# Result loads issued early, the transposes of the results started two units later, and the powers of the statistics spread over the units

### What is the reference?

```python
def reference(x, ctx_1024, mask_SxS2_ff0, g_xattn, g_ffn, up, down, perm):
    # x: 16 x 224 x 2048, ctx: 16 x 750 x 512, up: 16 x 128 x 512, down: 16 x 512 x 128, all float32
    x = x + tanh(g_xattn) * attention(layernorm(x), ctx, ctx, mask)      # 32 heads of 64, 8 heads of keys
    # feed-forward: columns permuted, then 16 small MLPs of 128 -> 512 -> 128, then permuted back
    t = layernorm(x).reshape(3584, 2048)[:, perm].reshape(3584, 16, 128)
    t = einsum('bhd,hdm->bhm', t, up)
    t = gelu(t, approximate=False)
    t = einsum('bhm,hmd->bhd', t, down)
    t = t.reshape(3584, 2048)[:, argsort(perm)]
    return x + tanh(g_ffn) * t.reshape(16, 224, 2048)
```

### Which lines change?

Three things move in the feed-forward stage. The two loads of a chunk's results stood together behind all stores of the chunk before it; now the first stands behind the store of that chunk's item 5 and the second behind item 7 (the last), and the groups begin at unit 64 + 13 instead of 64 + 11. The powers that make the inverse deviations (`deviation`, one for each chunk of rows) stood in a row ahead of GpSimd's first work; now only the first does, and the others stand inside the loop over the units, some ten units ahead of their use. SyncE's stores and loads of the statistics are interleaved to match, with the weights of head 2 ahead of the second of them and all other held weights ahead of the third. The amount of arithmetic and of traffic is the same.

```diff
--- before.py
+++ after.py
@@ -748,7 +748,7 @@
     RING = 8
     ZF, ZT = 8, 4
     ZROWS = COLS // ZT
-    ZBEGIN = 11
+    ZBEGIN = 13
     ITEMS = NC * 2 * ZT
 
     with ExitStack() as es:
@@ -892,14 +892,14 @@
             load_weights(1)
             store_stats(0)
             load_stats(0)
+            load_weights(2)
             store_stats(1)
             load_stats(1)
+            for head in range(3, HELD):
+                load_weights(head)
             for c in range(2, NC):
                 store_stats(c)
-            for head in range(2, HELD):
-                load_weights(head)
-            for row in range(2, NC):
-                load_stats(row)
+                load_stats(c)
             load_weights(HELD)
             load_weights(HELD + 1)
             load_stats(NC)
@@ -907,13 +907,17 @@
                 load_weights(head)
             load_stats(NC + 1)
             load_stats(NC + 2)
-            for c in range(NC):
-                load_z(c, 0)
-                load_z(c, 1)
-                for w in range(c * 2 * ZT, (c + 1) * 2 * ZT):
-                    store_item(w)
-                    if w % (2 * ZT) == ZT - 1 and c + 3 < NC:
-                        load_stats(NC + c + 3)
+            load_z(0, 0)
+            load_z(0, 1)
+            for w in range(ITEMS):
+                c, at = divmod(w, 2 * ZT)
+                store_item(w)
+                if at == 3 and c + 3 < NC:
+                    load_stats(NC + c + 3)
+                if at == 5 and c + 1 < NC:
+                    load_z(c + 1, 0)
+                if at == 7 and c + 1 < NC:
+                    load_z(c + 1, 1)
             for s in range(4):
                 sp.wait_ge(z_stored[s], 16 * sum(stores_of(w) for w in range(ITEMS) if w % 4 == s))
 
@@ -963,8 +967,6 @@
             deviation(0)
             for k in range(4):
                 gather(k)
-            for c in range(1, NC):
-                deviation(c)
             cut_down(0)
             normalize(0)
             cut_down(1)
@@ -977,6 +979,9 @@
                     gather(k + 4)
                 for head in heads_cut_at(k):
                     cut_down(head)
+                for c in range(1, NC):
+                    if k == max(0, c * HELD - 10):
+                        deviation(c)
                 if k + 3 < UNITS:
                     normalize(k + 3)
             scatter(UNITS - 2)
```

### What did one profiled run look like?

How to read it: one execution, slowest core, us unless ns; L and a number is a source line. 1 busy time by engine, 2 the same in 40 slices (tenths; PEclk the granted TensorE clock), 3 DMA queues, 4 the chain that set the end, 5 groups by cost and what they waited for, 6 DMA issues and landing times. The chain is left out here.

```text
span 2828.1 us, 65323 instructions
## 1 busy us (share of the span) xinstructions
PE 2584.4 (91%) x23876; PEld 1904.2 (67%) x23876; DVE 2124.1 (75%) x4151; ACT 1944.4 (69%) x3747; POOL 1500.3 (53%) x1231
## 2 busy tenths in 40 slices
PE   4999999999999999999999999993899989887785
PEld 3666666666666666666666666662788878776673
DVE  3878778788787887878878788773999898655462
ACT  3777777777777777777777777771666776555452
POOL 3454444544444444444445444435888898666550
PEclk9999999999999999999999999996999999999896
DMA  7142324423243232342323413216333345666655
GB/s 123 37 68 49 63 49 67 68 49 66 49 64 68 48 68 50 61 75 41 68 55 59 76 38 68 49 26 62 116 102 104 111 136 162 192 186 191 212 170 163
DMA packets 586219, 248.04 MB, mean 88 GB/s; under 512 B 454832, under 2 KB 564272, under 8 KB 585776
## 3 DMA queue, kind: packets, MB, share of 16 engines
q1 hardware_dynamic: 569520, 185.13, 31.7%
q0 software_dynamic: 16384, 58.74, 6.8%
HBM read 155.66 MB, written 88.11 MB: 86 GB/s over the span
## 5 line engine op out<-in xcount | busy, mean ns | idle before, releaser
L627 DVE CUSTOM_DVE_ANT_0 neg_scores<-s_ps,mask_sb 128x750 f32<-128x750 f32 x896 | 808.6, 934 | 385.3 <-PE s_ps L435 384.6
L546 ACT ACTIVATE probs_t<-pt_ps 125x384 f32<-125x384 f32 x1344 | 606.3, 485 | 396.3 <-PE pt_ps L445 395.6
L474 PE MATMUL o_ps<-probs_t,values 125*64 125x512 f32 (+1 forms) x3072 | 675.7, 554 | 1.0 <-ACT probs_t L546 1.0
L445 PEld LDWEIGHTS pt_ps<-ident,probs_b 64*125 64x125 f32 x5376 | 328.3, 185 | 310.2 <-issue 310.2
L372 POOL TENSOR_TENSOR att<-att,row_inv 128x512 f32<-128x512 f32 (+1 forms) x128 | 124.1, 969 | 699.3 <-DVE row_inv L653 635.2
L537 ACT ACTIVATE probs_a<-neg_scores,neg_max 128x750 f32<-128x750 f32 x448 | 412.1, 920 | 57.5 <-DVE neg_max L627 40.3
L537 ACT ACTIVATE probs_b<-neg_scores,neg_max 128x750 f32<-128x750 f32 x448 | 407.9, 910 | 19.3 <-DVE neg_max L627 18.7
L1118 DVE TENSOR_TENSOR hid_lo<-up_ps,hid_hi 128x896 fp32r<-128x896 f32 x256 | 277.4, 1084 | 168.5 <-ACT hid_hi L1088 164.4
L445 PE MATMUL pt_ps<-ident,probs_b 64*125 64x64 f32 x5376 | 389.8, 278 | 2.4 <-issue 2.4
L445 PEld LDWEIGHTS pt_ps<-ident,probs_a 64*125 64x125 f32 x5376 | 333.9, 186 | 77.5 <-issue 63.9
L445 PE MATMUL pt_ps<-ident,probs_a 64*125 64x64 f32 x5376 | 357.8, 265 | 27.4 <-issue 27.4
(11 more groups left out here) (82 smaller groups left out, 4286.3 us busy)
## 6 DMA issues: line engine op xcount, KB each, us to landing
x_raw<-in_x_dram SPq DMA_DIRECT2D x256, 112.0 KB, 3.7
x1t_scratch<-x1t_sb SPq DMA_DIRECT2D x128, 224.0 KB, 3.2
z_in<-zt_scratch SPq DMA_DIRECT2D x16, 1792.0 KB, 11.0
out_dram<-z_out SPq DMA_DIRECT2D x192, 128.0 KB, 2.5
values<-in_ctx_dram SPq DMA_DIRECT2D x64, 375.0 KB
keys<-in_ctx_dram SPq DMA_DIRECT2D x256, 92.0 KB
keys<-in_ctx_dram SPq DMA_DIRECT2D x256, 1.8 KB
w_raw<-in_L_ffn_up_dram SPq DMA_DIRECT2D x16, 256.0 KB, 2.7
```

What stands on the lines that cost most here:

```text
L445: last = pe.transpose(pt_ps[pt_bank(gg, half)][0:TT, t * DH:(t + 1) * DH], src[rows, t * TT:(t + 1) * TT], ident[rows, rows])
L474: last = pe.matmul(o_ps[rows, 0:width], values[slot][:, t, rows], probs_t[c][gg][:, :, t, :], start=(t == 0), stop=(t == NT - 1))
L546: act.activation(probs_part(j, gg, half), turned_part(gg, half), ACT.Copy).then_inc(pt_act, 1)
L627: dve.tensor_tensor_reduce(out=neg_scores[gg][:, :], in0=s_ps[gg][:, 0:T], in1=mask_sb[:, j, :], scale=-1.0, scalar=3.0e38, op0=ALU.add, o ...
```

### How fast was the old version?

| | |
|---|---|
| median of 3 runs | 2834.72 us (2831.12 to 2834.82) |
| profiled execution, time | 2829.91 us |
| its span, 65323 instructions | 2828.1 us |
| TensorE (PE) matmul busy, whole span | 2584.4 us (91%) |
| VectorE (DVE) busy | 2124.1 us (75%) |
| ScalarE (ACT) busy | 1944.4 us (69%) |
| GpSimd (POOL) busy | 1500.3 us (53%) |
| TensorE busy, 2160 to 2200 us (units without groups) | 40.00 of 40 us, granted clock 1.00 |
| TensorE busy, 2480 to 2520 us (units with groups) | 28.02 of 40 us, granted clock 0.83 |

### Did it help?

Faster: a run takes 2.8% less time than it did.

The changed kernel takes 2755.59 us (median of 4 runs, 2748.47 to 2759.93); the one before took 2833.17 us beside it (median of 4). The ratio is 0.9717, 95% interval 0.9704 to 0.9730: 77.6 us faster.

What follows compares the result with a forecast made beforehand. TensorE was taken as the limit where groups run, stopped eight times for result loads (81.6 us). 77 us from the results, plus 10 and minus 4 from the powers, net 83 us, gave 2752 us, range 2728 to 2782.

Steps and rivals of the forecast that it cites:

- the result part: Result loads and groups: 71 + 5 from waits, 10 from the clock, less 4 and 5, sum 77 us gained.
- the moved powers: GpSimd's powers moved into the unit loop: 10 us gained at the stage's head, 4 us lost delaying normalizations later.
- The room: Item 5 to the next chunk's first group: some 16 us for 2 issuing and 11.0 landing; first seven waits go, 71 us.
- loads under more traffic: Result loads beside more stores, gathers and scatters, DMA share rising from 0.65: 5 us lost.
- a steadier clock: TensorE's clock in chunks with groups: 0.09 of 40 us for each of six chunks, half counted, some 10 us gained.
- The last chunk's wait: Half of the last result load's wait goes, about 5 us, since groups follow each other faster in the late part.
- The late groups: Four more groups fall behind the last unit, each costing about 1 us more there: 4 us lost.
- this obstacle: At the stage's head the next weights wait behind the store and load of the second statistics; 10 us gain still counted.

### Why was the prediction right?

The time, 2755.6 us, lay 4 us from the forecast of 2752, and the main cause was the forecast one: the result loads are asked for ahead of their groups, and TensorE's waits for them fell from 81.6 to 2.9 us. That the forecast came so close is luck: the result part brought 14 us more than forecast and the moved powers 18 us less, and most of the two misses cancels.

**The cause of the gain.** Before, all stores of a chunk stood ahead of the next chunk's result load in SyncE's list, and those stores follow the very groups that TensorE works on. The load could so be asked for only when its data was already due, whenever the groups began. TensorE waited eight times for it, 81.6 us; after the change once, 2.9 us. With this part alone the kernel was 90.9 us faster (2739.66 against 2830.55), with the rest of the change alone 12.3 us slower. Placing the loads with the groups at their old start brought 76.3 us; starting the groups two units later with the loads in their old place brought 3.4 us and left 80.1 us of waiting. The place in the list is the cause. The two units of delay add 14.6 us once the loads are placed: with the groups at their old start 21.5 us of waits were left, 6.8 of them for the first chunk.

**The room, smaller than reckoned.** A chunk's results are transposed in eight items of two groups each, and the next chunk's first half is loaded behind the store of the sixth, item 5. The prediction reckoned some 16 us from item 5 to the first group of the next chunk, of which 2 us are issuing, against a landing of 11.0 us, and so no wait for the first seven chunks. The waits went, but the sum was wrong in two places. From the end of item 5's groups to the first group there are 15.1 to 15.4 us, as reckoned; but 5.4 us of them pass before the load is out, since VectorE starts to copy the second group only 2.5 us later and the item's four stores are issued first. The load is issued at 2438.81 us, behind groups that end at 2433.5, and is due at 2448.9. That leaves 9.7 to 10.1 us, less than the 11.0 counted for landing. It was enough because 11.0 us was the median over two halves that were issued together; the first halves, which TensorE waits for, landed in 8.9 to 9.7 us in chunks 1 to 6. The spare time was 0.0 to 0.9 us a chunk and not 3. In the changed kernel with all powers back in a row three first halves landed in 10.6 to 12.3 us, and waits of 0.8 to 2.5 us came back. The prediction also feared that loads under more traffic would be slower (5 us). Over both halves they landed in 9.4 us at the median, against 11.0, while the DMA share rose from 0.65 to 0.80 and more: the two halves of a chunk now go out 12 us apart (SyncE's queue has them at 2485.31 and 2497.42 us) and not together.

**The clock, too small by a little.** The prediction allowed 10 us for a steadier clock. Between the results of units 79 and 127 the trace before has 75.1 us at the lower level (0.50 of full speed, 1.2 GHz), the changed kernel none. The granted clock fell within each of the six waits and came back a few us after its end. Those six chunks got 82.8 us shorter, while the six waits in them were 69.1 us (81.6 less 1.8 for the first chunk and 10.7 for the last). The remaining 13.7 us are for the clock and whatever else the stops cost; no run separates these two. Of the 75.1 us, 28.2 lie behind the ends of the waits, where TensorE worked again; half of that, 14 us, is an estimate of the cost if TensorE alone set the pace there. The last chunk's wait went from 10.7 to 2.9 us, 7.8 instead of the 5 counted. So the result part was worth 85.6 us in the traces (501.5 to 415.9 us from the result of unit 63 on) where 77 were forecast. The profiled execution before is a short one in this stretch: the run with the rest of the change alone, whose result part is the old one too, has 508.1 us, 92.2 more than the changed kernel, and that agrees with the 90.9 measured.

**The late groups.** Four more groups behind the last unit were priced at 4 us. Of the two runs with placed loads, the one with groups at 64 + 13 takes 53.5 us from the result of unit 127 to the end, the one at 64 + 11 takes 46.8. The 6.7 us more are set against some 1.6 us saved in two units without groups (5.0 us and not 5.8), so about 5 us: the term held.

**The powers, wrong in sign.** The prediction took the moved powers for 10 us gained at the head and 4 lost later, net 6 us to the good. The runs have them at 12.3 us to the bad. Two steps failed:

- At the head 3.4 us were gained and not 10. Result 0 came 19.2 us earlier, but head 3's weights now stand behind the second statistics, and were asked for 7.9 us later than before (1980.11 against 1972.25 us). ScalarE waited 16.17 us for them to land. By unit 7 all but 3.4 us was spent, and 0.8 of these lie ahead of the stage. The prediction named this obstacle and gave it too small a price. Taking the powers out of the row did not help even here: with all eight in a row and only SyncE's new order, the head took 87.1 us from the first power to the result of unit 7, against 91.3 in the changed kernel and 92.0 to 94.0 in the kernel before and three runs with its head.
- In the units without groups it priced the powers that now stand there at 4 us in all. GpSimd, busy 35.49 of 40 us, looks as if it had slack for them. There is none. GpSimd's own list fills the 5.12 us of a unit: the row of a scatter's issue, a gather's issue and two tensor operations, and the gaps between them are issue time. Here the changed kernel, first GpSimd, then VectorE, around one power:

```profile
2060.62 1.16 POOL L940 DMA_INDIRECT zt_scratch<-xg,rows_of  x1 [0.16 <-POOL xnorm L964]
2062.08 0.97 POOL L933 DMA_INDIRECT xg<-x1t_scratch,rows_of  x1 [0.30 <-issue]
2063.07 2.63 POOL L928 TENSOR_TENSOR rstd<-var,power 128x14 f32<-128x14 f32 x1
2065.70 1.14 POOL L959 TENSOR_TENSOR centered<-xg,mean_w 128x448 f32<-128x448 f32 x1
2066.91 1.15 POOL L964 TENSOR_TENSOR xnorm<-centered,rstd_w 128x448 f32<-128x448 f32 x1
2068.24 1.19 POOL L940 DMA_INDIRECT zt_scratch<-xg,rows_of  x1 [0.17 <-POOL xnorm L964]
2069.73 0.99 POOL L933 DMA_INDIRECT xg<-x1t_scratch,rows_of  x1 [0.30 <-issue]
2070.72 1.19 POOL L959 TENSOR_TENSOR centered<-xg,mean_w 128x448 f32<-128x448 f32 x1
...
2078.52 1.14 POOL L959 TENSOR_TENSOR centered<-xg,mean_w 128x448 f32<-128x448 f32 x1 [2.79 <-DMA xg<-x1t_scratch,rows_of]
```

```profile
2063.94 1.08 DVE L1123 TENSOR_TENSOR hid_lo<-up_ps,hid_hi 128x896 fp32r<-128x896 f32 x1
2068.10 0.39 DVE L1114 CAST x_hi<-xnorm 128x448 fp32r<-128x448 f32 x1 [3.08 <-POOL xnorm L964]
2068.53 0.63 DVE L1116 TENSOR_TENSOR x_lo<-xnorm,x_hi 128x448 fp32r<-128x448 f32 x1
```

One unit of GpSimd goes from scatter issue to scatter issue, 5.1 us without a gap to fill; the one with a power takes 7.6 us. VectorE sits idle for 3.08 us until the normalization comes, and TensorE's next unit waits for VectorE in turn (10.1 us in five such waits from 2035 to 2240 us, the longest 2.6). With five powers in the stretch of units 8 to 63, 13.2 us, and 6.6 us of waits for gathers, the stretch was 306.2 us, against 288.0 without the powers and with 1.2 us of waits, in the run with the result loads and groups alone changed. With six more powers put in, 15.6 us, the kernel gained 63.0 us and not 77.6 (two occasions, the second figure uncertain by 9 us); in the traces the stretch grew by 9.9 us while 13.2 us of powers came in and 4.9 us of waits went.

**What else the new order costs.** With the powers put back in a row and SyncE left as changed, the stretch still took 300.2 us, since five gathers arrived late, 15.1 us of waiting in all. Four of them were issued within 0.5 us behind a pair of 1.8 KB statistics stores and landed in 9.0 to 9.5 us, where the median is 3.3. In the changed kernel itself such waits are 6.6 us, and 0.5 us in the run with the powers and SyncE's statistics alone changed, which has the same stores at the same places in its lists. That the stores delay the gathers rests on their place in time and on the packets (5888 below 512 bytes against 2176), and on no run that moves the stores alone: it is likely and not shown. The Trainium skill (DMA: Bandwidth & Descriptors, Rules for kernel authors) says that an access pattern whose last dimension is strided becomes one descriptor per element; each of these stores moves 448 single elements, whose neighbours in HBM lie in different partitions. The trace agrees: four pairs would be 3584 such packets, the stretch has 3712 more below 512 bytes than the run without them, and 1.8 KB took 6.9 us (mean) and 9.3 us (inverse deviation) at the median to land.

**Sum.** Forecast: 77 from the results, 6 from the powers, 83 in all. By the runs of the parts: 90.9 and -12.3, 78.6 in all, measured 77.6. The total was hit far more closely than its parts, by misses of 14 and 18 us in opposite directions; the change would have gained more, 90.9 us, without the moved powers.

### What carries over to other kernels?

A load that shares an in-order list with stores is asked for when the last store ahead of it may go, and starting its consumers later moves it along with them; put it at the first place where its data and its buffer are free, and then give it its landing time in units of work, counted from its issue in SyncE's queue. The changed kernel stops short of this: the last scatter of chunks 1 to 6 had landed 5.4 to 9.3 us before their load went out behind item 5, with less than 1 us to spare; no run tried an earlier place. An engine at 35.5 of 40 us with all of its idle time put down to issue has no slack: read the cycle from one of its instructions to the same one of the next unit (here 5.12 us, the pace of the kernel itself) before anything is placed in its loop. When a change has several parts, sum them against landmarks of the work, for a large gain hides a loss beside it.

### What did the runs show of the hardware?

VectorE's busy time is no measure of its work while GpSimd runs. In the kernel before, without groups, VectorE was busy 39.72 of 40 us with 40 instructions and looked like the limit; in the changed one it did 37 in 26.09 us. In the stretch from 2060 to 2240 us these are the two splitting operations, before and after (line, shapes and count, busy us and mean ns, idle time before):

```profile
L1111 DVE TENSOR_TENSOR x_lo<-xnorm,x_hi 128x448 fp32r<-128x448 f32 x36 | 50.1, 1393 | 1.2
L1109 DVE CAST x_hi<-xnorm 128x448 fp32r<-128x448 f32 x36 | 37.8, 1049 | 0.0
```

```profile
L1116 DVE TENSOR_TENSOR x_lo<-xnorm,x_hi 128x448 fp32r<-128x448 f32 x33 | 20.6, 626 | 1.1
L1114 DVE CAST x_hi<-xnorm 128x448 fp32r<-128x448 f32 x33 | 13.0, 394 | 53.3 <-POOL xnorm L964 53.3
```

The same cast took 1049 ns and then 394, the same subtraction 1393 and then 626. In the changed kernel they run as soon as GpSimd's normalization has ended, while GpSimd issues DMAs; before, they ran over its tensor operations (the cast from 2069.46 to 2070.58 us and the subtraction from 2070.61 to 2072.07, while GpSimd had its own two from 2069.14 to 2070.31 and from 2070.40 to 2071.60). The Trainium skill (SBUF — State Buffer, SBUF: two separate sides) says that VectorE and GpSimd share a pair of ports under an exclusive lock, that a VectorE instruction needs it in a 2-port mode or with two inputs in SBUF, and that the one which comes second waits out the other's whole instruction. The two durations agree with that, and so does `hid_lo`, a subtraction with one of its inputs in PSUM, with 1076 ns before and 1082 after; whether the cast runs in such a mode the trace does not say, and no run tried the lock by itself.
